# Two-layer cross-attention kernel: the weight arrays in DRAM are stored block by block instead of row by row

**Profiler page.** How to read it: one execution, slowest core, us unless ns; L and a number is a source line. 1 busy time by engine, 2 the same in 40 slices (tenths; PEclk the granted TensorE clock), 3 DMA queues, 4 the chain that set the end, 5 groups by cost and what they waited for, 6 DMA issues and landing times.

```text
span 149.3 us, 3478 instructions; the slowest of 8 cores (146.4 to 149.3 us)
## 1 busy us (share of the span) xinstructions
PE 137.5 (92%) x1264; PEld 113.3 (76%) x1264; DVE 105.9 (71%) x231; ACT 93.9 (63%) x183; POOL 69.3 (46%) x129
## 2 busy tenths in 40 slices
PE   5978999999999999798899989899998999989991
PEld 5966685778889998797588665555887797979980
DVE  5629767999999799988949998930464513672872
ACT  3021298753994098489964889999406368459850
POOL 4402059972799789872176232000234252724700
PEclk9999999999999999999959999999999999999999
DMA  3899999992000000000000000000000000000002
GB/s 108 116 334 352 260 282 340 350 327 90 2 2 4 0 0 0 4 0 0 4 0 0 0 0 4 2 0 4 0 0 4 2 4 0 0 4 0 0 0 70
DMA packets 2767, 9.98 MB, mean 67 GB/s; under 512 B 448, under 2 KB 768, under 8 KB 2112
## 3 DMA queue, kind: packets, MB, share of 16 engines
q1 hardware_dynamic: 2672, 9.73, 21.3%
q10 hardware_dynamic: 80, 0.05, 0.1%
HBM read 9.51 MB, written 0.26 MB: 65 GB/s over the span
## 4 chain that ended last, share of the span: by engine, by line
PE 40%; DVE 25%; POOL 11%; ACT 8%; issue 6%; DMA 6%; SPq 1%; DVEq 0%; ACTq 0%; POOLq 0%
PE banks L1114 7%; DVE negmax_of L1757 7%; DMA xs<-in_x_dram 6%; PE banks L1244 4%; PE banks L1338 4%; PE banks L1404 4%; POOL hid_lo L1055 3%; PE banks L1124 3%; PE banks L1270 3%; PE banks L1286 3%; DVE six L1692 2%; DVE ext L1872 2%; POOL rstd L1013 2%; POOL ints L1062 2%; DVE rowz_b L1706 2%
## 5 line engine op out<-in xcount | busy, mean ns | idle before, releaser
L1062 POOL TENSOR_SCALAR ints<-lev_kv,qs 128x512 fp32r<-128x512 int16 x12 | 9.3, 779 | 27.5 <-ACT lev_kv L1560 27.5
L1124 PE MATMUL banks<-ident 128*128 128x128 f32 x124 | 20.0, 309 | 1.6 <-POOL ident L999 1.6
L1124 PEld LDWEIGHTS banks<-ident 128*128 128x128 f32 x124 | 17.9, 219 | 3.0 <-POOL ident L999 1.5
L1757 DVE TENSOR_REDUCE negmax_of<-banks 128x4 f32<-128x1024 f32 x16 | 19.2, 1218 | 1.5 <-PE banks L1231 1.1
L1588 ACT ACTIVATE probs<-banks 128x1024 f32<-128x1024 f32 x16 | 15.2, 1034 | 1.1 <-PE banks L1270 1.0
L1049 POOL TENSOR_TENSOR w_lo<-w,w_hi 128x512 fp32r<-128x512 f32 x8 | 10.1, 1280 | 10.0 <-ACT w_hi L1458 10.0
L1055 POOL TENSOR_TENSOR hid_lo<-hid,hid_hi 128x256 fp32r<-128x256 f32 x16 | 11.8, 763 | 0.6 <-ACT hid_hi L1609 0.6
L1872 DVE TENSOR_REDUCE ext<-raw 128x1 f32<-128x1024 f32 (+2 forms) x10 | 11.9, 1198 | 0.0
L1041 POOL TENSOR_TENSOR xs<-xs,rows 128x256 f32<-128x256 f32 x16 | 11.6, 747 | 0.6 <-DVE rowz_b L1706 0.6
L1870 DVE TENSOR_REDUCE ext<-raw 128x1 f32<-128x1024 f32 (+2 forms) x10 | 11.9, 1203 | 0.0
L1604 ACT ACTIVATE hid<-banks,vec 128x256 f32<-128x256 f32 x16 | 7.3, 472 | 5.2 <-PE banks L1114 5.1
(11 more groups left out here) (220 smaller groups left out, 379.9 us busy)
## 6 DMA issues: line engine op xcount, KB each, us to landing
raw<-in_w_dram SPq DMA_DIRECT2D x3, 1024.0 KB, 23.3
w<-in_w_dram SPq DMA_DIRECT2D x2, 1024.0 KB, 11.6
raw<-in_w_dram SPq DMA_DIRECT2D x4, 512.0 KB, 17.0
rows<-in_rows_dram SPq DMA_DIRECT2D x1, 640.0 KB, 14.1
xs<-in_x_dram SPq DMA_DIRECT2D x2, 256.0 KB, 5.6
w<-in_w_dram SPq DMA_DIRECT2D x2, 256.0 KB, 7.5
w<-in_w_dram SPq DMA_DIRECT2D x2, 192.0 KB, 7.3
out_dram<-xs SPq DMA_DIRECT2D x2, 128.0 KB, 1.8
```

Source lines behind the costliest of these rows:

```text
L1062: nc.gpsimd.tensor_scalar(ints1[:, o:o + ROUND], levels(int(rest[0])), qs[:, 4, i:i + 1], qs[:, 3, i:i + 1], ALU.min, ALU.max).then_inc(S( ...
L1124: nc.tensor.matmul(o[:, 0:WARM_N], ident[:], ident[:, 0:WARM_N], start=True, stop=True)
L1757: nc.vector.tensor_reduce(negmax_of[:, g, t, 4 * qd:4 * qd + 4].rearrange("p (h par) -> p par h", par=2), o.rearrange("p par (h k) -> p pa ...
```

**Starting point.**

| | before |
|---|---|
| time, median of 3 runs (lowest, highest) | 151.47 us (151.05, 157.86) |
| profiled execution: its own time | 151.29 us |
| its span, first to last instruction, slowest core (1) | 149.3 us |
| spans of the 8 cores | 146.4 to 149.3 us |
| PE / DVE / ACT / POOL busy | 137.5 / 105.9 / 93.9 / 69.3 us |
| DMA packets, bytes | 2,767, 9.98 MB |
| share of DMA in the chain that ended last | 6% |

**Reference program.**

```python
def layer0(x, y, ...):              # all weights plain fp32
    q = layernorm(x) @ Wq           # 256 -> 256, 16 heads of 16
    k, v = split(layernorm(y) @ Wkv)  # 192 -> 2 * 256
    x = x + softmax(q k^T * scale) v @ Wproj + bproj
    return x + gelu(layernorm(x) @ W1 + b1) @ W2 + b2      # 256 -> 1024 -> 256

def fake_quant_w(w):                # per tensor, 8 bits
    delta = (max(w) - min(w)) / 255
    zp = round(-min(w) / delta)
    return (clip(round(w / delta) + zp, 0, 255) - zp) * delta

def layer1(x, ctx, ...):            # every weight goes through fake_quant_w
    x = attn(layernorm(x), layernorm(x), q1, k1, v1, o1) + x   # self-attention
    x = attn(layernorm(x), ctx, q2, k2, v2, o2) + x            # cross-attention
    return geglu_ff(layernorm(x), ff1, ff2) + x                # 256 -> 2 * 1024 -> 256
```

**Modification.** The host cuts both weight arrays at the borders of the loads and stores each block (128 or 96 rows of 2 to 8 KB) contiguously, one after the other, in a flat DRAM array. Each load reads its block from there, and the destination in SBUF is as before.

```diff
--- before.py
+++ after.py
@@ -86,6 +86,16 @@
 
 LOADS1 = [(OFF1["q1"], 1024), (OFF1["v1"], 1024), (OFF1["k2"], 1024), (OFF1["q2"], 1024), (OFF1["ff1"], 2048),
           (OFF1["ff1"] + 2048, 2048), (OFF1["ff2"], 2048)]
+
+
+BLOCKS0, BLOCKS1, _at = {}, [], 0
+for _name, (_tiles, _n) in W0.items():
+    BLOCKS0[_name] = (_at, CK if _name in ("k0", "v0") else 128, _tiles * _n)
+    _at += BLOCKS0[_name][1] * BLOCKS0[_name][2]
+_at = 0
+for _o, _n in LOADS1:
+    BLOCKS1.append((_at, 128, _n))
+    _at += 128 * _n
 
 MLP0 = ("w1", "w2")
 SPLITS, NSPLITS = {}, 0
@@ -980,11 +990,14 @@
                         sp.dma_start(rows[:], rows_in.rearrange("r d -> (r d)").unsqueeze(0).broadcast_to(
                             [128, len(ROWS) * D]).rearrange("p (r d) -> p r d", d=D)).then_inc(S("rows_loaded"), 16)
                     elif what in W0:
-                        o, n, p_ = OFF0[what], W0[what][0] * W0[what][1], CK if what in ("k0", "v0") else 128
-                        sp.dma_start(w0[0:p_, o:o + n], w0_in[0:p_, o:o + n]).then_inc(S(f"{what}_loaded"), 16)
+                        at_, p_, n = BLOCKS0[what]
+                        sp.dma_start(w0[0:p_, OFF0[what]:OFF0[what] + n], w0_in[at_:at_ + p_ * n].rearrange(
+                            "(p n) -> p n", p=p_)).then_inc(S(f"{what}_loaded"), 16)
                     else:
-                        o, n = LOADS1[int(what[3:])]
-                        sp.dma_start(raw1[:, o:o + n], w1_in[:, o:o + n]).then_inc(S(f"{what}_loaded"), 16)
+                        o = LOADS1[int(what[3:])][0]
+                        at_, p_, n = BLOCKS1[int(what[3:])]
+                        sp.dma_start(raw1[:, o:o + n], w1_in[at_:at_ + p_ * n].rearrange(
+                            "(p n) -> p n", p=p_)).then_inc(S(f"{what}_loaded"), 16)
                 elif name == "store":
                     t = int(rest[0])
                     sp.wait_ge(S(f"x_out{t}"), 1)
@@ -1932,6 +1945,8 @@
     w0 = pack({"k0": a["L0_xattn_Wkv"][:, :D], "v0": a["L0_xattn_Wkv"][:, D:], "q": a["L0_xattn_Wq"], "proj": a["L0_xattn_Wproj"], "w1": a["L0_xattn_W1"],
                "w2": a["L0_xattn_W2"]}, W0)
     w1 = pack({n: a[f"L1_xattn_{n}_w"].T for n in W1}, W1)
+    w0 = _np.concatenate([w0[:p_, OFF0[n]:OFF0[n] + w_].reshape(-1) for n, (_, p_, w_) in BLOCKS0.items()])
+    w1 = _np.concatenate([w1[:, o_:o_ + w_].reshape(-1) for o_, w_ in LOADS1])
     vec = _np.zeros((128, NV), w0.dtype)
     for name, n in VEC.items():
         v = a[_VECTORS[name]].reshape(n, -1).T
```

**Effect.** The kernel now needs 1.0% less time.

The time after is 149.8 and 149.5 us, against 151.0 to 151.5 us before; the ratio of the two kernels is 0.990, 95% interval 0.985 to 0.994, so 1% or 1.5 us of 151 us. Only executions in which no core's clock fell far are compared here (two of six after, three before), since in the other four of the kernel after one to four cores, core 2 each time, had a mean granted clock of 0.93 to 0.97 and the median of all six, 156.1 us, is no measure of the change. The profiled execution is one of those four: core 2 ran at 1.2 GHz in place of 2.4 GHz from about 70 to 90 us, long after the loads are in.

What follows compares the result with a forecast made beforehand. The prediction took the chain of waits through the second half of x at the start as the bound, bulk loads having no waiter; a third of about 2 us gained, nothing else: 151.5 - 0.6 = 150.9 us, range 149.3 to 152.2.

Steps and rivals of the forecast that it cites:

- faster bulk loading would not matter: Loads from 12 to 30 us: no compute engine waits for them, so faster ones end earlier and the kernel does not.
- the path runs through x1 and a weight block early on: Start, core 1: VectorE idles 2.2 us for the second half of x, TensorE waits 1.1 us for a weight block.
- The largest gain that the forecast allowed: Gaining side, at the start: the whole 2.2 and 1.1 us of waits are removed, giving 148.2 us.
- most of the slowness would stay: Low rate at 5 to 8 us: x, contiguous and exposed to eight cores starting at once, stays mostly slow.
- a third of about 2 us: Gain at the kernel's start, 0.6 us; nothing removed later and nothing added.
- the term was one number: The start's gain, a third of about 2 us, given as a single 0.6 us off 151.5 us.
- The feared overtaking: Start: later loads overtake on some engines or cores collide in banks; x's second half lands 1.5 us later, 153.0 us.
- held likeliest: Whole kernel: a change within 2%, chance 0.88; faster by over 2% 0.08, slower by over 2% 0.04.

**Why the prediction was right, and which of its terms was too small.**

**Main cause.** The gain of 1% (ratio 0.990, interval 0.985 to 0.994) comes from three of the thirteen loads: the 2 KB-wide weight blocks q, k0 and v0 of the first layer, which stand in the queue ahead of x1, the second half of x. With rows 24,576 bytes apart they were read slowly: 113 to 221 GB/s in 5 to 8 us, against 216 to 275 GB/s from blocks. That kept back x1 and the three blocks themselves: VectorE idled up to 2.2 us for x1 and TensorE up to 1.5 us for a weight block. With these three made contiguous and nothing else, VectorE began on x1 at 9.36 us on average in place of 10.43 us, and the spans of cores at full clock fell by 0.84 ± 0.29 us; with the layer 1 array alone in blocks they moved by -0.03 ± 0.34 us. Contiguity as such is not needed: rows padded to 26,624 bytes, still strided, gave 204 to 279 GB/s and spans 0.63 ± 0.25 us shorter.

**That faster bulk loading would not matter** was right. From 12 us on the rates hardly differ between the layouts (core 1: 279 and 352 GB/s after, 283 and 336 before), and no engine waits for the layer 1 loads in either. The slack is limited, though. With q, k0, v0 and proj at a row pitch of 8,192 bytes, four cores moved only 158 to 185 GB/s in 8 to 12 us (core 0: 167, against 365). Core 0 lost nothing to speak of, but on cores 3 and 7 VectorE waited 1.4 us for a layer 1 block and TensorE 0.77 us after it.

**That the path runs through x1 and a weight block early on** was right, but the forecast gave the lead to x1, from core 1 alone. In the kernel before, six cores were held up at the start: three (1, 2 and 5) by x1 and three (0, 3 and 7) by TensorE's wait for a weight block. On core 3, TensorE's first scores product, where the two paths meet, came 1.68 us earlier after the change, as its first weight product did (1.70 us), and the last addition 1.72 us; VectorE's start on x1 moved by 1.91 us. Over the profiles of all eight kernels, the 39 cores with a granted clock of 0.995 or more show the span rising by 0.85 us for each microsecond that VectorE starts later on x1 (correlation 0.93), and by 1.09 us for each microsecond that the first scores product starts later (correlation 0.99). The largest gain that the forecast allowed, 148.2 us, added core 1's waits of 2.2 and 1.1 us; the two run side by side, and on core 1 the scores came 1.35 us earlier, as x1 did, while the first weight product came 0.95 us earlier.

**That most of the slowness would stay, because x itself is contiguous and all cores start at once,** was the step that failed. It led to "a third of about 2 us", 0.6 us; the measured ratio is worth 1.5 us. The pitch was the main part of the slowness: the mean rate rose from 152 to 235 GB/s. Core 1 had x1 1.35 us earlier and its 2.2 us of idle time cut to 0.56 us. On core 3 the 1.75 us wait for x1 and the 1.5 us that TensorE waited for weights went altogether, and the last addition came 1.72 us earlier.

**That the term was one number** was a second weakness in it. The cores gained very unequally: on core 6 VectorE began on x1 at 9.47 us before and at 9.49 us after, on core 3 1.91 us earlier. The mean gain of cores at full clock is 0.6 to 1.0 us (146.5 us, against 147.1 to 147.4 us), not far from the forecast, but the metric is the slowest core, and it is the late ones that were helped: in the two profiles the spans went from 146.4 to 148.2 us down to 146.2 to 146.9 us. How much of the 1.5 us comes from that, and how much from small losses of clock on single cores (core 1 of before, 149.3 us, had a clock of 0.989), was not separated.

**The feared overtaking** (x1 1.5 us later, 153.0 us) did not happen; the latest start on x1 in the changed kernel is 9.94 us, against 11.29 us. The 149.5 and 149.8 us lie in the range of 149.3 to 152.2 us, but only 0.2 and 0.5 us above its lower end and 1.4 and 1.1 us below the 150.9 us, and the size stayed within 2%, as was held likeliest.

**Left open:** whether addresses collide, and in which bits. Pitches of 24,576 bytes are slow, 26,624 fast, 32,768 in between (191 GB/s), and with 8,192 bytes for q, k0, v0 and proj the first stage is fast (221 GB/s) but the next one slow on four of eight cores. The last three were profiled once each. That reads of several engines meet in the same part of the memory fits these numbers and was only argued.

**What to carry to other kernels.**

Where a kernel begins with a burst of loads, look for the stage in which the DMA engines are busy but the rate is low, and for what stands in the queue ahead of the first transfer that an engine waits for; the row pitch of those few loads in DRAM is worth testing with a padding of one line on the host before anything is laid out anew. Read the wait on every core, not on one: a cause that hits the cores unequally counts in full on the slowest, and the wait that ends last can be another one there. The bulk behind the first waited-for transfer can be slower at no cost only up to its slack: in the kernel before nobody waited for it at 301 to 373 GB/s in 8 to 12 us, but two of the four cores at 158 to 185 GB/s waited 1.4 us.

**What the runs showed of the hardware that was not expected.**

- The stage in which the 2 KB-wide strided blocks are read (5 to 8 us, eight cores) ran at 152 GB/s on average with rows 24,576 bytes apart and at 246 GB/s with rows 26,624 bytes apart, with the DMA engines about equally busy (0.86 and 0.88 on average).
- The slowness reaches back to the issuing engine: in the kernel before, SyncE needed 2.98 us on core 1 for the three issues that follow x1's, and 1.37 us in the changed one.
- Cores at the same program and layout differed by a factor of two in the early rate (core 1 113 GB/s, core 6 221 GB/s, before). Why some are spared was not tried.
- After 12 us the difference between the layouts hardly shows (283 and 336 GB/s on core 1 before, 279 and 352 after), though w1 and w2 and the layer 1 blocks were strided too; they are 4 or 8 KB wide. Whether width or time is the reason was not tried.
